# Layer norm of the local layers: the feature halves added on VectorE, the mean as one product on TensorE

## The diff under test

Before the mean, DVE adds the first half of `mid` and the shifted second half into `mid_sum` (a tile of `hidden` that is free at that time; for the last chunk `l_sum`, a slice of `k_ring`). PE multiplies `mean_w` with this one tile, so that the mean is one fp32 product and not two. A new semaphore, `mid_summed`, tells PE that the sum is there. The variance is left with its two products.

```diff
--- before.py
+++ after.py
@@ -955,6 +955,8 @@
         ffn_taken = [sem(f"ffn_taken{b}") for b in range(2)]
         carried = sem("carried")
         sq_dev = sem("sq_dev")
+        mid_summed = sem("mid_summed")
+        mid_sum, l_sum = hidden[:, 2 * KD, :], k_ring[:, KD, :]
         ln_done = sem("ln_done")
         dev_done = sem("dev_done")
         scaled = sem("l_scaled")
@@ -1231,7 +1233,8 @@
                 def late_mean():
                     pe.wait_ge(v_out, WPC * LAST)
                     pe.wait_ge(late_mid, KD)
-                    late_fill(2, [(wt.mean_w[:, :], x) for x in shifted(l_mid)])
+                    pe.wait_ge(mid_summed, LAST)
+                    late_fill(2, [(wt.mean_w[:, :], l_sum)])
 
                 def late_variance():
                     pe.wait_ge(sq_dev, LAST)
@@ -1244,13 +1247,11 @@
                         ffn_fill(g, m, WO, [(wt.wo[:, p, m * P:(m + 1) * P], o_ring[:, bass.ds(g % 2, 1), p, :].rearrange("p o n -> p (o n)"))
                                             for p in range(HEADS // 2)])
 
-                def shifted(src):
-                    return src[:, 0, 1:], src[:, 1, 0:CH]
-
                 def mean(g):
                     for m in range(KD):
                         pe.wait_ge(ffn_taken[m], (g - 2) * USES[m] + WO + 1)
-                    ffn_fill(g, 0, MEAN, [(wt.mean_w[:, :], x) for x in shifted(mid)])
+                    pe.wait_ge(mid_summed, g - 1)
+                    ffn_fill(g, 0, MEAN, [(wt.mean_w[:, :], mid_sum)])
 
                 def variance(g):
                     pe.wait_ge(sq_dev, g - 1)
@@ -1719,6 +1720,16 @@
                         room = x_room(n)[:, 2 * m:2 * m + 2, :].rearrange("p t n -> p (t n)")
                         nc.vector.tensor_tensor(room, back[n % 2][m][:, :], room, ALU.add).then_inc(summed, 1)
 
+                def sum_mid(g):
+
+
+                    for m in range(KD):
+                        if late(g):
+                            dve.wait_ge(late_mid, m + 1)
+                        else:
+                            dve.wait_ge(ffn_taken[m], (g - 2) * USES[m] + WO + 1)
+                    nc.vector.tensor_tensor(l_sum if late(g) else mid_sum, mid_of(g)[:, 0, 1:], mid_of(g)[:, 1, 0:CH], ALU.add).then_inc(mid_summed, 1)
+
                 def centre(g):
                     if late(g):
                         dve.wait_ge(late_ready, 3)
@@ -1791,6 +1802,7 @@
                             hidden_tile(g, lf, 3)
                         if last_but_one and w == 3:
                             add_attention(g + 1, n + 1)
+                            sum_mid(g + 1)
                         if new:
                             rotate(g, w, la)
                         if not forward and W == 0:
@@ -1801,6 +1813,7 @@
                             take_next(g, la, lf)
                         if forward and w == 0 and not late(g):
                             add_attention(g, n)
+                            sum_mid(g)
                             centre(g)
                         if forward and w == 2:
                             hidden_tile(g, lf, 1)
```

## The computation

```python
def _layer(x, wqkv, qs, ksc, wo, lg, lb, w1, b1, w2, b2):
    h = shift_token(x)                     # features 128..255 come from the token before
    ...                                    # local attention in windows of 128, gives o
    x = x + o @ wo
    h = shift_token(x)
    mu = h.mean(-1, keepdims=True)
    var = h.var(-1, keepdims=True)
    h = (h - mu) / jnp.sqrt(var + 1e-05) * lg + lb
    h = h @ w1 + b1
    a, g = jnp.split(h, 2, axis=-1)
    h = a * jax.nn.gelu(g, approximate=False)
    x = x + h @ w2 + b2
    return x
```

## Baseline

| | |
|---|---|
| time, median of 3 runs | 2303.22 us (2302.21 to 2305.33) |
| profiled execution | 2310.06 us, its span 2308.3 us |
| PE busy | 2197.8 us (95%), 14592 matmul records |
| DVE busy | 1620.2 us (70%) |
| ACT busy | 1375.1 us (60%) |
| chain that ended last | PE 51%, DVE 2%, issue 1%, ACT 1% |
| its largest line | PE ffn L1199, 24% |
| mean granted TensorE clock | 0.97 of full speed |

### Profiler output for the unedited kernel

One profiled execution on the slowest core, in us unless ns is written; L12 is line 12 of the kernel. 1 busy time (PEld: TensorE's weight loads), 2 busy tenths in 40 slices (PEclk: granted clock), 3 DMA queues, 4 the chain that ended last, 5 costly groups with the idle time before them and its releaser, 6 DMA issues.

```text
span 2308.3 us, 43409 instructions
## 1 busy us (share of the span) xinstructions
PE 2197.8 (95%) x14592; PEld 1287.6 (56%) x14592; DVE 1620.2 (70%) x3785; ACT 1375.1 (60%) x2547; POOL 614.2 (27%) x493
## 2 busy tenths in 40 slices
PE   7869999999999987989999999999999999999998
PEld 4533333334333335656766766756766766766755
DVE  5767999999999936666566665656666665655635
ACT  2214888888888864645655645645655645655633
POOL 4521300000000005423333333323333233333302
PEclk9975999999999998999999999999999999999999
DMA  4575111122211112210000000000010000000122
GB/s 139 181 236 173 57 57 57 56 66 66 66 47 57 43 63 94 95 37 1 1 0 0 0 0 0 27 1 1 9 37 1 1 0 0 0 0 0 55 92 73
DMA packets 76984, 108.96 MB, mean 47 GB/s; under 512 B 14204, under 2 KB 49360, under 8 KB 76752
## 3 DMA queue, kind: packets, MB, share of 16 engines
q1 hardware_dynamic: 76864, 107.30, 14.6%
HBM read 68.74 MB, written 43.95 MB: 49 GB/s over the span
## 4 chain that ended last, share of the span: by engine, by line
PE 51%; DVE 2%; issue 1%; ACT 1%; DVEq 0%; ACTq 0%
PE ffn L1199 24%; PE l_ps_o L1157 5%; PE ring L1145 5%; PE ring L1185 4%; PE ps_v L1132 3%; PE ps_q L1132 3%; PE ps_k L1132 2%; PE ring L1169 2%; PE ring L1187 1%; DVE l_probs L1675 1%; PE ring L1188 0%; ACT k_ring L1481 0%; DVE l_probs L1687 0%; ACT l_probs L1489 0%; PE ps_k L1221 0%
## 5 line engine op out<-in xcount | busy, mean ns | idle before, releaser
L669 DVE TENSOR_REDUCE maxima<-ps_m 128x1 f32<-128x512 f32 x1024 | 629.7, 683 | 30.7 <-PE ps_m L549 26.7
L737 ACT ACTIVATE probs<-ps_st 128x1024 f32<-128x1024 f32 x512 | 521.0, 1025 | 172.0 <-PE ps_st L576 152.8
L549 PE MATMUL ps_m<-k_st,q_st 48*128 48x512 f32 x1024 | 398.2, 472 | 19.8 <-DMA k_st<-ks 15.6
L576 PE MATMUL ps_st<-q_st,k_st 50*128 50x512 f32 x1024 | 373.3, 450 | 2.3 <-DMA q_st<-max_rows 1.9
L1489 ACT ACTIVATE l_probs<-l_probs,l_neg_max 128x256 f32<-128x256 f32 x512 | 254.0, 498 | 194.8 <-DVE l_neg_max L1675 194.8
L592 PE MATMUL ps_o<-probs,v_st 128*32 128x256 f32 x4096 | 327.4, 398 | 0.1
L1675 DVE CUSTOM_DVE_ANT_1 l_probs<-ring,l_mask 128x256 f32<-128x256 f32 x384 | 140.1, 421 | 198.5 <-PE ring L1185 198.0
L576 PEld LDWEIGHTS ps_st<-q_st,k_st 50*128 50x128 f32 x1024 | 157.2, 189 | 198.4 <-issue 176.5
L1468 ACT COPY p_turned<-ring 128x512 f32<-128x512 f32 x256 | 140.4, 599 | 163.7 <-PE ring L1145 163.5
L1094 POOL TENSOR_SCALAR clipped<-sumsq 128x16 f32<-128x16 f32 x64 | 16.1, 252 | 765.7 <-DVE sumsq L1642 765.7
L549 PEld LDWEIGHTS ps_m<-k_st,q_st 48*128 48x128 f32 x1024 | 169.4, 193 | 53.0 <-DVE maxima L669 31.3
(11 more groups left out here) (192 smaller groups left out, 3879.7 us busy)
## 6 DMA issues: line engine op xcount, KB each, us to landing
qs<-split SPq DMA_DIRECT2D x16, 512.0 KB, 3.5
ks<-split SPq DMA_DIRECT2D x16, 512.0 KB, 5.1
q_st<-qs SPq DMA_DIRECT2D x64, 128.0 KB, 2.5
k_st<-ks SPq DMA_DIRECT2D x64, 128.0 KB, 3.2
o<-o_sb SPq DMA_DIRECT2D x32, 256.0 KB, 2.4
hidden<-o SPq DMA_DIRECT2D x17, 256.0 KB, 6.5
x_in<-in_L_attn_x_dram SPq DMA_DIRECT2D x8, 512.0 KB, 5.6
v<-v_sb SPq DMA_DIRECT2D x16, 256.0 KB, 4.7
```

The costliest lines, as they stand in the source:

```text
L549: nc.tensor.matmul(bank(base, use)[:, :], q_st[u][r, qt * P:(qt + 1) * P], k_st[u][r, h * CH:(h + 1) * CH], start=True, stop=True).then_in ...
L576: mm = nc.tensor.matmul(ps_st[j][:, h * CH:(h + 1) * CH], k_st[u][r, kt * P:(kt + 1) * P], q_st[u][r, h * CH:(h + 1) * CH], start=True, st ...
L669: nc.vector.tensor_reduce(maxima[:, par, side(e), tile + e // 4, e % 2:e % 2 + 1], bank(base, k + e)[:, :], AX_X, ALU.max).then_inc(m_used, 1)
L737: nc.scalar.activation(probs[:, kt % 4, j, :], ps_st[j][:, :], ACT.Exp, scale=float(G_DIM) ** -0.5).then_inc(exp_done, 1)
```

## Timing with the edit

Change in run time: -0.49%.

The changed kernel takes 2292.7 us, the kernel before 2303.63 us (medians of nine runs each, side by side). The ratio is 0.9951, with a 95% interval of 0.9936 to 0.9967: 0.5% faster, about 11 us, with an interval from 7.6 to 14.7 us.

What follows compares the result with a forecast made beforehand. The prediction took PE to bound the local layers: 13.8 us of removed product time less 1.5 us of waits gave 12.3 us, so 2291 us, 8 times in 10 between 2288 and 2297, with chance 0.90 of faster.

Steps and rivals of the forecast that it cites:

- PE bounds the local layers, and what is behind the mean moves with PE: Local layers: PE is busy nine tenths and more, the chain that ended last runs through it; what follows the mean moves along.
- A product costs 0.86 us, not the sum of its records' durations: Chunk's mean on PE: one product less removes two records starting 0.43 us apart, 0.86 us for each of 16 chunks, 13.8 us.
- The copies of the probabilities on ACT, for which the products behind the mean wait, don't catch the gain: Behind the mean: ACT's copies end at 1441.16, ahead of the new 1441.3 at which PE wants the first.
- The addition fits into DVE's idle time: DVE after the second addition to mid: it idles 2.97 us until the mean comes; the added addition takes about 0.65 us.
- PE waits 0.1 us a chunk for the sum, 1.5 us in all: Ahead of the mean: sum ends 0.65 to 1.08 us after mid, so PE waits 0.1 us in each of 15 chunks.
- No stop of 1 us or more by the fresh wait: PE at the mean: the rival stop of 1 us or more each time would give 2306 us; slower had chance 0.03.
- The sum of it: Whole kernel: 13.8 us of PE time less 1.5 us of waits gives 12.3 us gain, so 2291 us.

## Review

### Why the kernel got faster, and where the prediction was right and wrong

The main cause: in each of 16 chunks PE, whose ordered stream sets the pace of the local layers, runs one fp32 product of 128x512 less in the mean, and the chunk gets 0.87 us shorter. With the addition and PE's wait kept and the second product put back, the stretch from the first layer norm to the end took 1300.65 us, like the kernel before (1300.50 us); with one product over a single half, and neither addition nor wait, it took 1287.22 us, like the changed kernel (1287.36 us).

- **PE bounds the local layers, and what is behind the mean moves with PE.** Right. The distance of two chunks went from 84.81 to 83.93 us.
- **A product costs 0.86 us, not the sum of its records' durations.** Right. Its two records of 592 ns start 0.43 us apart; the chunk got 0.87 us shorter, where durations would have said 1.18 us. For the last chunk the chain shows 0.86 us in place of 1.72 us.
- **The copies of the probabilities on ACT, for which the products behind the mean wait, don't catch the gain.** Right, but narrowly. Those products start 0.95 us behind the mean's start, where they started 1.81 us behind it, so the full 0.86 us arrives; the copies end only 0.12 us ahead of them (1428.85 and 1428.97 in one chunk). With both products in the mean it was 0.98 us.
- **The addition fits into DVE's idle time.** Right, with its size a little under: forecast at 0.65 us from a pair of subtractions that overlap, it measured 0.69 us. The Trainium skill (VectorE: DVE Perf Modes, the section on the trn2 errata of SBUF sources) has (N + 151) / 0.96 ns for an fp32 addition of two tensors, 691 ns at N = 512; the trace agrees, with a median of 692 ns.
- **PE waits 0.1 us a chunk for the sum, 1.5 us in all.** This step failed. The start behind DVE's own result was taken as up to 0.43 us, from a row of another DVE operation, the carry of a column of x; at the addition it is 0.10 us. The sum ended 0.26 us before the product and 0.15 us before the load of its weights, and PE did not wait: leaving out addition and wait saved nothing (0.14 us in 1287).
- **No stop of 1 us or more by the fresh wait.** Right. With the addition made twice, one behind the other, the sum ended 0.73 us later and PE really waited: it loaded the mean's weights 0.05 us behind the sum's end, and the chunk got 0.63 us longer. So the wait cost no more than the delay of that load, and the sum had 0.10 us of room.
- **The sum of it.** 12.3 us and 2291 us were forecast; 2292.7 us is the median, 10.9 us under before, and the stretch from the first layer norm to the end shows 13.1 us. The forecast holds, but its nearness is partly luck, as two errors nearly cancel: 1.5 us of waits were subtracted that do not exist, and another loss of 1.2 us was not foreseen.

That loss is at the change of layer. Of 15 distances from chunk to chunk 12 shrank by 0.85 to 0.88 us; the distance over the reload of the wqkv weights was 91.80 us both before and after, and the next shrank only from 84.82 to 84.29 us. There PE stands idle for 5.17 us in both kernels while DVE splits the new weights, and then starts at the lower clock. The third number from the end of a row is the granted clock. The kernel before, from PE's restart to the clock's return, then three slices of 1 us each around it:

```profile
1517.89:1521.32 3.43, 3.43 (x8) 2.75 (x9) 0.00 (x0) 0.47 (x1) 0.00 (x0) 0.50 0.00 0
1519.89:1520.89 1.00, 1.00 (x4) 0.81 (x3) 0.00 (x0) 0.04 (x1) 0.00 (x0) 0.50 0.00 0
1520.89:1521.89 1.00, 1.00 (x5) 0.78 (x5) 0.27 (x1) 0.56 (x1) 0.00 (x0) 0.79 0.00 0
1521.89:1522.89 1.00, 1.00 (x9) 0.86 (x8) 0.42 (x1) 0.36 (x1) 0.00 (x0) 1.00 0.00 0
```

After:

```profile
1504.70:1510.76 6.06, 6.06 (x16) 4.81 (x17) 0.69 (x1) 1.14 (x2) 0.00 (x0) 0.50 0.00 0
1508.69:1509.69 1.00, 1.00 (x4) 0.79 (x3) 0.42 (x1) 0.00 (x0) 0.00 (x0) 0.50 0.00 0
1509.69:1510.69 1.00, 1.00 (x6) 0.80 (x5) 0.00 (x0) 0.47 (x1) 0.00 (x0) 0.50 0.00 0
1510.69:1511.69 1.00, 1.00 (x8) 0.76 (x7) 0.73 (x2) 0.82 (x3) 0.00 (x0) 0.97 0.00 0
```

Before, PE began again at 1517.89 and ran at 0.50, the 1.2 GHz level, for 3.43 us; after, it began at 1504.70 and ran at 0.50 for 6.06 us. After, all twelve products of q and k ran 0.43 us apart from the second on; before, the spacing fell to 0.23 us during the eighth. Over both distances 2 x 0.87 - 0.53 = 1.2 us were lost. An estimate from the two spacings gives the same: of 2.63 us more at the lower level the share 1 - 0.23 / 0.43 is lost, 1.2 us. So the stretch's sum is 16 x 0.87 = 13.9 us, less 1.2 us at the reload, and 0.4 us more in the first and the last chunk (87.60 to 86.45 us and 43.10 to 42.10 us between starts), which is 13.1 us. In the first chunk the kernel before also had 3.41 us at 0.50 (1040.04 to 1043.45 us), where the changed kernel had the full clock throughout; how much of the 0.4 us that makes is not shown.

The five profiled kernels bear out that the loss at the reload goes with the clock. The time at 0.50 behind PE's restart, and what the distance over the reload and the next had together over two undisturbed distances of the same kernel, were 3.43 and 7.0 us in the kernel before, 3.75 and 7.1 us with the sum but both products, 5.31 and 7.9 us with two sums, 5.92 and 8.2 us with a single half and no sum, 6.06 and 8.2 us in the changed kernel. The addition and its wait are no part of it, as the kernel without them lost as much. Whether one product less moved the moment at which the clock came back, or chance did, is open: there is one profile of each kernel.

The difference between 13.1 us in the trace and 10.9 us in the medians lies inside the interval of the ratio (7.6 to 14.7 us).

### What to carry to other kernels

Where one engine's ordered stream sets the pace, an operation taken out of it is worth the distance between the starts of its records, on top of nothing else, provided that what replaces it is ready when the stream gets there. That room is read as the time from the last input's end to the first instruction of the stream that stands behind the wait, here the load of the weights and not the product. It was 0.94 us, of which the addition with its start used 0.79 us and the handing over of the result 0.05 us, so that 0.10 us was left; the other engine's idle time of 2.97 us says nothing about it. Where runs vary by as much as the effect, cut the span at a marker ahead of the changed code and compare that stretch. Here two pairs of kernels with the same products on PE agreed to 0.2 us in it (1300.50 and 1300.65 us, 1287.36 and 1287.22 us), while whole times of one kernel differed by 10 us. Look at the granted clock inside the stretch too, as one idle time of 5.17 us made 1.2 us of difference there.

### What the runs showed of the hardware

- The difference ahead of the local layers goes with the early stage. In the first 220 us, with the same code in all, the granted clock was 0.80, 0.84, 0.80, 0.84 and 0.85 (before, after, one half without sum, sum with two products, two sums), and the first layer norm began at 1007.8, 1000.1, 1007.8, 999.5 and 999.2 us. Two runs of the changed kernel with mean clocks of 0.969 and 0.977 over the whole span took 2297.37 and 2288.41 us. What makes the clock differ there was not tried.
- After 5.17 us of idle time PE ran at the 1.2 GHz level again, for 3.43, 6.06, 5.92, 3.75 and 5.31 us in the same five executions, though the idle time was the same. In the kernel before that was seven products and a part of the eighth, in the changed one all twelve. The Trainium skill (TensorE: Matmul & The Clock Gate, section "What's actually happening") says of a kernel's start that this number varies from run to run, with 6, 11 or 14 for one kernel; the traces here show such a spread after a stop inside a kernel. The Trainium skill (TensorE: Matmul & The Clock Gate, section "Wait — 56ns, not 53.3ns?") has distances between starts for 512 columns, 426.7 ns at the lower level and 215.7 ns at the upper. The rows agree at the lower level (0.43 us) and differ at the upper, where these fp32r products start 0.23 us apart.
- A DVE operation that waited for the one before it by a semaphore started 0.10 us after its end (1426.97 to 1427.07), and, where the addition was made twice, the second one 0.04 us after the first (1430.27 to 1430.31).
- PE loaded the weights for a product 0.05 us after the end of the DVE operation that it waited for (1431.00 to 1431.05).
